# Another order of work in the head, in node 0 and between nodes 0 and 1 of an eight-core attention kernel

**Trace summary.** One profiled execution on the slowest core, in us unless ns is written; L12 is line 12 of the kernel. 1 busy time (PEld: TensorE's weight loads), 2 busy tenths in 40 slices (PEclk: granted clock), 3 DMA queues, 4 the chain that ended last, 5 costly groups with the idle time before them and its releaser, 6 DMA issues.

```text
span 4104.4 us, 65525 instructions; the slowest of 8 cores (4085.4 to 4104.4 us)
## 1 busy us (share of the span) xinstructions
PE 3870.2 (94%) x20850; PEld 1605.6 (39%) x20850; DVE 1771.9 (43%) x3110; ACT 1924.0 (47%) x2019; POOL 39.4 (1%) x78
## 2 busy tenths in 40 slices
PE   5998988899999999999999999999999999999895
PEld 2333343334443334444444444444444444433331
DVE  3554544443443433444344334433443444335566
ACT  1345200254454265555555555554554555566664
POOL 0000000000000000000000000000000000000000
PEclk8999999999999999999999999999999999999997
DMA  9876785638656457765666674566555645544331
GB/s 172 176 168 160 150 216 123 134 124 236 182 167 206 157 181 225 211 178 193 215 193 197 204 235 147 208 206 202 165 213 195 196 152 187 183 155 147 134 130 65
DMA packets 174571, 727.10 MB, mean 177 GB/s; under 512 B 14832, under 2 KB 64240, under 8 KB 138736
## 3 DMA queue, kind: packets, MB, share of 16 engines
q1 hardware_dynamic: 83184, 402.38, 27.8%
q0 software_dynamic: 9568, 122.31, 16.4%
q10 hardware_dynamic: 81504, 198.22, 15.7%
HBM read 685.78 MB, written 163.58 MB: 207 GB/s over the span
## 4 chain that ended last, share of the span: by engine, by line
PE 87%; DMA 6%; DVE 4%; issue 3%; ACT 1%; DVEq 0%; ACTq 0%; SPq 0%; POOL 0%; POOLq 0%
PE psR L659 49%; PE psS L801 16%; PE psC L817 15%; PE psM L827 4%; DMA vh<-ST 2%; DMA KV<-kh 1%; PE psS L720 1%; PE psR L667 1%; DMA fus<-ST 1%; DMA Wr<-attn_wqT 1%; DMA kh<-ST 1%; PE psC L734 1%; DMA Wr<-ffn_Wk 1%; DVE NB L985 1%; DVE SRC L1005 0%
## 5 line engine op out<-in xcount | busy, mean ns | idle before, releaser
L1183 ACT ACTIVATE Pb<-psS,negC 128x1024 bf16<-128x1024 f32 x1536 | 1667.2, 1113 | 1558.7 <-PE psS L801 1262.5
L801 PE MATMUL psS<-QH,KV 128*128 128x512 bf16 x3072 | 918.4, 381 | 20.3 <-ACT Pb L1183 13.9
L817 PE MATMUL psC<-Pb,KV 128*128 128x512 bf16 x3072 | 916.1, 380 | 21.8 <-DVE ctxf L1066 11.4
L817 PEld LDWEIGHTS psC<-Pb,KV 128*128 128x128 bf16 x3072 | 297.9, 98 | 391.6 <-issue 41.4
L801 PEld LDWEIGHTS psS<-QH,KV 128*128 128x128 bf16 x3072 | 271.0, 98 | 422.7 <-issue 158.9
L659 PE MATMUL psR<-ctxn,Wr 128*128 128x512 bf16 x1664 | 397.9, 385 | 12.3 <-DVE ST L870 7.7
L659 PE MATMUL psR<-SRC,Wr 128*128 128x512 bf16 x1536 | 359.6, 380 | 8.1 <-DMA SRC<-x1b 7.7
L659 PE MATMUL psR<-NB,Wr 128*128 128x512 bf16 x1408 | 331.8, 380 | 5.0 <-DVE QH L870 2.0
L659 PE MATMUL psR<-qE,Wr 128*128 128x512 bf16 x1408 | 329.8, 379 | 4.0 <-DVE qE L1118 2.1
L1056 DVE CAST ST<-psR 128x512 bf16<-128x512 f32 x192 | 132.7, 691 | 412.7 <-PE psR L659 403.6
L870 DVE TENSOR_SCALAR QH<-psR,small_sb 128x512 bf16<-128x512 f32 x192 | 144.1, 751 | 334.3 <-PE psR L659 334.1
(11 more groups left out here) (156 smaller groups left out, 2507.5 us busy)
## 6 DMA issues: line engine op xcount, KB each, us to landing
Wr<-cvt SPq DMA_DIRECT2D x68, 2048.0 KB, 9.2
KV<-kh ACTq DMA_DIRECT2D x190, 512.0 KB, 4.6
KV<-vh ACTq DMA_DIRECT2D x376, 256.0 KB, 4.5
Wr<-fus SPq DMA_DIRECT2D x36, 2048.0 KB, 9.5
kh<-ST SPq DMA_DIRECT2D x24, 1024.0 KB, 17.5
vh<-ST SPq DMA_DIRECT2D x24, 1024.0 KB, 16.5
qR<-qsp SPq DMA_DIRECT2D x24, 1024.0 KB, 13.7
qsp<-qE SPq DMA_DIRECT2D x21, 1024.0 KB, 12.1
```

The source lines that it names most:

```text
L801: mm = te.matmul(out=psS[:, (i % 2) * 1024 + h * 512:(i % 2) * 1024 + h * 512 + 512], lhsT=Kr[U % 2][:, kt * 128:(kt + 1) * 128], rhs=qh4[ ...
L817: mm = te.matmul(out=psC, lhsT=Vr[U % 2][:, kt, :], rhs=Pf[:, i % 9, h * 512:(h + 1) * 512], start=(kt == 0), stop=(kt == 15))
L1183: ac.activation(out=Pf[:, i % 9, :], in_=psS[:, (i % 2) * 1024:(i % 2) * 1024 + 1024], func=AF.Exp, bias=negC[:, 4 + s, u:u + 1], scale=1. ...
```

**Starting point.**

| what | value |
|---|---|
| time, median of 3 runs | 4103.82 us (4102.7 to 4108.03) |
| the profiled execution: its own time / span of its slowest core | 4105.4 us / 4104.4 us |
| TensorE matmul busy, whole span | 3870.2 us (94%) |
| VectorE / ScalarE busy, whole span | 1771.9 us (43%) / 1924.0 us (47%) |
| 0 to 50 us: TensorE busy, DMA share | 16.79 us, 0.97 |
| 50 to 100 us: TensorE busy, DMA share | 42.08 us, 1.00 |
| 100 to 150 us: TensorE busy, DMA share | 43.65 us, 1.02 |
| 600 to 650 us: TensorE busy | 39.73 us |
| 750 to 800 us: TensorE busy | 39.43 us |
| 1300 to 1400 us: TensorE busy, granted clock | 85.27 us, 0.91 |

**Reference program.**

```python
# layer 0: causal attention with low-rank keys and values, then a layer norm
q = x @ wq; k = (x @ wk_down) @ wk_up; v = (x @ wv_down) @ wv_up
x = _layernorm(x + softmax(mask(q @ k.T * scale)) @ v @ wo)
# a chain of six attention nodes, edges and projections of 1024 x 1024, 2048 tokens, 8 heads
for c in range(6):
    q = ew[c, 0] * (nodes[in_q] @ We[eq] + be[eq])
    k = ew[c, 1] * (nodes[in_k] @ We[ek] + be[ek])
    v = ew[c, 2] * (nodes[in_v] @ We[ev] + be[ev])
    o = _mha(q, k, v, Wq[c], Wk[c], Wv[c], Wo[c])      # all keys, no mask
    nodes[c] = act_w[c] * o + q
x = _layernorm(x + _layernorm(nodes[5]))
```

**Change tried.** Other passes are put between the links of chains in four places, and a guard of ScalarE's is tested every 64 steps in place of every 94.

- Head: the two `kl` passes of block 1 go between the links of block 0's offset chain.
- Node 0: the passes were 4 `kh`, 4 `vh`, 2 `qh`, with 2 `qh` left for slot 0. Now they are 2 `kh`, `qh` 0, 2 `kh`, `vh` 0, `qh` 1, 3 `vh`, `qh` 2, with `qh` 3 left for slot 0; the third copy `cvt` keeps its place behind `vh` 2, the fourth goes from behind the first `qh` to right behind the last `vh`.
- Slot 0: `kh` of node 1 comes first and `qh` 3 after it.
- Bridge: the first `kh` pass of node 2 goes between the links of the end of slot 3; the others each move one slot ahead, so that the last slot of node 1 has none.

```diff
 def first_node():
...
-    for b in range(4):
-        out += heads_pass("kh", 0, b, []) + [(("stk", 0, b), 0)]
-        out += [(("cvt", 0), 0)] if b == 1 else []
-    for b in range(4):
-        out += [(("vh", 0, b, t, ns), 8) for t in range(4) for ns in range(2)] + [(("stv", 0, b), 0)]
-        out += [(("cvt", 1), 0)] if b == 0 else [(("cvt", 2), 0)] if b == 2 else []
-    q0, q1 = heads_pass("qh", 0, 0, []), heads_pass("qh", 0, 1, [])
-    return out + q0 + [(("km", 0), 1), (("cvt", 3), 0)] + q1[:1] + weave(neg_chain(4, 1), q1[1:])
+    kh = [heads_pass("kh", 0, b, []) + [(("stk", 0, b), 0)] for b in range(4)]
+    vh = [[(("vh", 0, b, t, ns), 8) for t in range(4) for ns in range(2)] + [(("stv", 0, b), 0)] for b in range(4)]
+    qh = [heads_pass("qh", 0, b, []) for b in range(3)]
+    out += kh[0] + kh[1] + [(("cvt", 0), 0)] + qh[0] + kh[2] + kh[3] + vh[0] + [(("cvt", 1), 0), (("km", 0), 1)] + qh[1] + vh[1]
+    return out + weave(neg_chain(4, 2), vh[2]) + [(("cvt", 2), 0)] + vh[3] + [(("cvt", 3), 0)] + qh[2]
@@ slot_fill
-    kh = heads_pass("kh", n, qb, [])
+    kq = qb + 1 if n == 2 else qb
+    kh = heads_pass("kh", n, kq, []) if kq < 4 else []
...
     if s == 0:
-        q2, q3 = heads_pass("qh", 0, 2, []), heads_pass("qh", 0, 3, [])
-        return q2[:2] + weave(neg_chain(5, 1), q2[2:]) + q3 + kh[:2] + weave(neg_chain(6, 2), kh[2:]) + kn1 + stk
+        return kh + kn1 + stk + heads_pass("qh", 0, 3, [])
...
+    if kq == 4:
+        kh, vh, stk, stv = vh, [], stv, []
@@ bridge
-    return (tot + rec + hl + bc + [(("wo", 0, 3, m), 8) for m in range(CH)] + [(("nst", 0, 3), 0)]
+    kh = heads_pass("kh", 2, 0, [])
+    return (tot + kh[:1] + rec + kh[1:2] + hl + kh[2:3] + weave(bc, kh[3:]) + [(("stk", 2, 0), 0)]
+            + [(("wo", 0, 3, m), 8) for m in range(CH)] + [(("nst", 0, 3), 0)]
@@ work_order
-    seq = [e for e, _ in x_projections(0)]
+    first, second = x_projections(0), x_projections(1)
+    na, nb, nc, neg = first[-4:]
+    seq = [e for e, _ in first[:-4] + [na, nb] + second[:1] + [nc] + second[1:2] + [neg]]
```

More of the change, by code:

```diff
@@ L148, in slot_fill @@
     pc, pq = divmod(s - 1, 4)
-    late = neg_chain(4 + 4 * c + 2, 2) if qb == 1 and c else []
+    late = neg_chain(4 + 4 * c + 2, 2) if qb == 1 else []
     if c == 5:
@@ L165, in slot_fill @@
     vh = [(("vh", n, qb, t, ns), 8) for t in range(4) for ns in range(2)] if n >= 2 else []
-    stk, stv = [(("stk", n, qb), 0)], [(("stv", n, qb), 0)] if n >= 2 else []
+    stk, stv = [(("stk", n, kq), 0)] if kq < 4 else [], [(("stv", n, qb), 0)] if n >= 2 else []
     cvt = []
@@ L186, in slot_fill @@
         vq = [(("vh", 1, pq, t, ns), 8) for t in range(4) for ns in range(2)] + [(("stv", 1, pq), 0)]
-        out += kn1 + stk + cvt + wo + qe + weave(ready, vq[:7]) + vq[7:] + heads_pass("qh", q, pq, [])
+        out += kn1 + stk + cvt + wo + qe + weave(ready + late, vq[:7]) + vq[7:] + heads_pass("qh", q, pq, [])
     return out
@@ L255, in work_order @@
         if qb == 0:
-            fill = chain + preps + [(("wol", g, ns), 4) for g in range(2) for ns in range(2)]
+            fill = (chain[2:5] + weave(chain[5:], preps[:8]) + preps[8:] + [(("wol", g, ns), 4) for g in range(2) for ns in range(2)])
         else:
@@ L1175, in scalar_program @@
                     s, u = slot_of(i // 8)
-                    if i % 94 == 0:
+                    if i % 64 == 0:
                         ac.wait_ge(S["v_ev"], no[plan.neg_of[4 + s]])
```

**Estimate beforehand.** TensorE was taken to bound the kernel with its work unchanged, so only its idle time at four places counted. The terms, 13 + 7.7 + 5 + 4 - 14, gave about 16 us won: 4088 us, range 4071 to 4101 us.

**Effect.** About level: a run takes 0.26% more time than it did.

The changed kernel takes 4117.48 us, median of 8 runs, beside 4103.51 us before: the ratio is 1.0026 with a 95% interval of 1.0015 to 1.0037. It is slower by a quarter of a per cent, where 4088 us had been forecast. In three of the eight runs one die ran at a lower granted clock; the other five have a median of 4115.96 us, every ratio and every experiment's time is of such undisturbed runs alone, and of the trace with the head undone only cores 0 to 3 are read.

A forecast was written before the change was run, and what follows sets the result against it.

The forecast's parts named there:

- A pass fills the 19.1 us of the bridge; 13 us won: Bridge, last eviction to output projection: a pass of about 14 us fills 19.1 us, a few microseconds stay; 13 us won.
- The slots of node 1 lose the pass: Slots of node 1: they lose the pass of 64 matmuls, about 14 us, that now fills the bridge.
- One pass, 14 us shorter, follows the last store; 14 us lost: Node 0's last values: one pass instead of two hides their 39.2 us store while the weight copies still run; 14 us lost.
- The waits for a half of `ST`, the tile that passes are evicted into; 5 us won: Node 0's passes: query passes cover stores behind waits of 7.1 and 7.3 us; first and last value pass still wait; 5 us won.
- The wait of 7.7 us for node 1's source goes: Slot 0: a query pass between the two passes sharing a buffer removes the 7.7 us wait for node 1's key source.
- Head, 4 us won: Head: the offset chain's gaps, about 7 us together, are filled, but later weights will be waited for instead; 4 us won.
- The way to slower that the forecast named: Node 0's last store: both copies, closer together, stretch it by another 24 us, ending at 4112 us; chance of slower 0.06.

**Why the prediction was wrong.**

The forecast was 4088 us, between 4071 and 4101; 4117.48 us was measured. The main cause is in two terms; a pass, one projection of one block, is 14 us of TensorE's time in both. The wait for node 0's last values grew by 18 us (6.5 to 24.7 us on the mean core) because a store that two weight copies stretch from 12 to some 40 us lost one of the two passes that covered it. And the pass moved into the bridge, the stretch between the attention of nodes 0 and 1 with no attention step under it, gained nothing: bridge and slot 7, the last quarter of node 1's attention, together lost 10.7 us where 13 us were to be won. With the bridge and node 1 put back as before, the ratio to the kernel before fell from 1.0026 to 0.9997; with the two copies moved away from the store as well it was 0.9952 (4087.6 us). That this is the time of the forecast is chance: the forecast kept the bridge's pass and left the copies.

- **"A pass fills the 19.1 us of the bridge; 13 us won."** This step failed, by 24 us together with slot 7 below, and it is the largest error. The gap runs from the last eviction ahead of the bridge to the output projection. TensorE's idle time in it was 11.8 us, all of it waits for VectorE, so no pass could have won 13 there. And VectorE was busy for 14.1 of 20 us there, 8.69 of the second 10, while the pass brings VectorE work of its own: 1.24 us a group for eviction and square, some 10 us for eight groups, and two more reductions. Between the links of the chain that ends the softmax, the two banks of the tile `psR` make each group of the pass wait for the last one's eviction: a group and a link take 2.96 us, about as long as one behind the other (1.73 us and 1.25). Put as a whole behind the chain, the pass made the stretch 99.3 us, just the 85.0 of before and a pass; between the links it was 102.3. The 3 us more are on the cores whose clock fell while the pass ran: 98.4 us on the two cores fastest there, whose clock stayed mostly full, 103.3 to 106.1 us on five. On core 3 a group of eight matmuls took 2.45 to 3.57 us in place of 1.89. Core 3, the slowest, shows the lower clock in the rows. The columns are PE, PEld, DVE, ACT and POOL busy, granted clock, DMA share, GB/s; the first row is core 3's, the second core 5's:

```profile
1340.00:1350.00 10.00, 8.07 (x21) 2.36 (x22) 6.49 (x13) 0.00 (x0) 0.00 (x0) 0.62 0.01 2
```

```profile
1320.00:1330.00 10.00, 5.80 (x25) 2.07 (x24) 7.49 (x13) 0.00 (x0) 0.00 (x0) 1.00 0.24 74
```

  The Trainium skill, "TensorE: Matmul & The Clock Gate", section "A second HAM failure mode: psum-queue depth-cycling", says that short idle times between groups make the clock swing between its two levels; these rows agree for core 3, and core 5 shows that the same order can also run without it. The clock fell in this stretch without the pass too, to 0.50 before the change, but only the small links ran then.
- **"The slots of node 1 lose the pass."** The pass moved into the bridge was to be missing from the last slot of node 1, slot 7, at full length. Slot 7 gave back 6.6 us of 14, and TensorE's idle time in it rose from 0.3 to 5.7 us on the mean core. 1.8 us of that, on every core, is a wait for VectorE to scale the context of the slot before (`ctxn`), which the missing pass had covered. The rest is the load of keys, which takes 18 to 24 us on the five cores that wait for it: on core 1 the chain of waits has

```profile
1829.07 22.60 DMA KV<-kh
```

  and TensorE waits 7.3 us for it. Before, this slot took 139.5 us on all eight cores, with the same weight copy in it, but the copy was issued 17 us behind a group of large transfers (2048 KB of weights, a source, a store); without the pass it is issued 2 us behind the last of them and runs beside them. With the copy moved some 30 us later in the slot it met the next such group, and the wait grew, to 12.8 us on core 3. No run had the copy clear of both, so the traces show this cause and no experiment proves it.
- **"One pass, 14 us shorter, follows the last store; 14 us lost."** The mechanism was right, the size too small: slot 0 lost 20.4 us net of its work, 18 of them in the wait; the rest is not traced. From the issue of the last store to the point where TensorE had nothing left but the product with the values, 33.9 us passed before (732.50 to 774.66, less the wait of 8.2) and 16.5 us after (742.98 to 786.06, less 26.6): the cover fell by 17.4 us, not 14, since the offset chain and the pass's own small waits left with it. The store and the load behind it took the same together, 40.2 us before and 40.5 after on the mean core. With the two copies moved into slot 0 the store takes 12.2 us and the kernel 11.5 us less.
- **"The waits for a half of `ST`, the tile that passes are evicted into; 5 us won."** Too small: none of them is left (longest 0.7 us), and the stage of node 0's passes won 15.4 us. Two value passes had been expected to wait still; with query passes between, neither did.
- **"The wait of 7.7 us for node 1's source goes."** It went, from slot 1, where it had stood. But a wait of 2.3 to 4.5 us for weights is in its place (3.1 us on the mean core), so this term won 4.2 us. That slots 1 to 3 are 7.3 us shorter is in part something else: TensorE's idle time in them fell by 4.7 us in all, the rest is not traced.
- **"Head, 4 us won."** Right in kind: the head is 8.6 us ahead after 16 product groups and 2.4 us at the end of the products. With the head put back as before the trace shows no loss at that point, and that point moves by 2 us from run to run; more than 2 us can't be put down to the head.

The sum, measured by the same terms on the mean core: head -2.4, passes -15.4, slots 1 to 3 -7.3, slot 0 +20.4, bridge and slot 7 +10.7, slots 4 to 6 +0.8, the rest +2.2, is +9.0 us, against the 8.8 us of the spans.

The way to slower that the forecast named, a last store stretched by another 24 us, didn't come true: it kept its length. (On four cores the store did grow, from some 18 us to 37 to 39, but the load behind it shrank by as much.) The kernel got slower by the shorter cover and by the bridge, whose 13 us had been counted as won in that way too.

**What to carry to other kernels.**

Before idle TensorE time is filled, look at what the engine it waits for does in that time: work that needs the same evictions and the same two banks was not hidden by it here. Work between a store and the load that reads it back is cover; count it before taking any away, at the store's longest time and on all cores. A long copy that no one waits for can still stretch the transfers beside it. Taking a pass out of a slot moves such a copy against the other transfers, and so does moving the copy: list what is issued within its 15 to 30 us, before and after, and put it where the next load has the most slack.

**What the runs showed of the hardware.**

A copy of a weight from f32 to bf16 within HBM, issued on GpSimd's queue, stretches what runs beside it. A store of 1024 KB took 12.2 us without it and 39.7 us beside two of them, and the 2048 KB weight load issued just ahead of the store 10.2 and 37.8 us. A load of 256 KB took 4.2 us without and 22.5 us with a copy and only loads of its own kind beside it. Where a copy, a weight load and two more transfers ran together, a load of 256 KB took 30.4 us and loads of 512 KB of keys, 4.6 us in the median of all, 22.6 and 29.4 us. The DMA queues of the changed kernel from 700 to 760 us, core 3 (packets, MB, share of 16 engines):

```profile
q0 software_dynamic: 144, 3.67, 54.9%
q1 hardware_dynamic: 2144, 2.16, 10.6%
```

The copies' packets hold 32 KB and took 4.7 us each on their engine, the store's 1 KB and 0.05 us. The Trainium skill, "DMA: Bandwidth & Descriptors", section "Queues, rings and completion order", says that each DMA engine takes turns between its queues packet by packet; with packets of such unequal size the small ones would be held up as they are here. The rows agree with that, but no run changed the size of a packet, so it isn't shown.

The same program and order ran the bridge with the clock at or near its full level on some cores and lowered on others: 98.4 us and 103.3 to 106.1 us.
